# Reordering the self-attention unit of a transformer block, and moving one load and eight additions at the start of its feed-forward

## The chip, the cores and the metric

One core of a Trainium2 chip runs the whole program. The metric is the device time of one launch in microseconds. The granted TensorE clock was 0.99 of full speed over the span, so the core ran at its upper level (2.4 GHz) nearly all the time.

## The reference

The input x is (2, 1024, 256). The program computes one transformer block with residuals. S is 1024 tokens per batch, there are 16 heads of 64, the cross-attention context has 77 tokens.

```python
x = x + block(_layernorm(x), cond[:, None, :], ctx, ...)
x = x + ffn(_layernorm(x), w1, b1, w2, b2)

def block(x, t, context, ...):
    x = mha(adaln(x, t), itself, wq, wk, wv, wo, bo) + x      # self, softmax over 1024 keys
    x = mha(adaln(x, t), context, ...) + x                    # cross, softmax over 77 keys
    u = adaln(x, t) @ w1 + b1
    a, gate = jnp.split(u, 2, axis=-1)
    return a * gelu(gate) @ w2 + b2 + x
```

ffn is a two-layer network whose activations are rounded to 8 bits and whose weights are rounded to three values. The residual of the outer line needs the original x again, long after the kernel has overwritten it with the normalised one.

## The kernel before

Self-attention is worked in 16 units of two heads (8 head pairs, 2 batches), cross-attention in 16 units as well; then comes the gated feed-forward (`up`, `down`) interwoven with the quantised one.

A self-attention unit g has 16 chunks c0 to c15: c0 to c7 are the first head, c8 to c15 the second. A chunk is worked in four steps on four engines:

- `scores`: PE multiplies keys by queries for 256 keys and 512 queries, four matmuls of 512 columns, into one of two PSUM buffers. It waits until the exponentials of the chunk two before have been read out of that buffer.
- `exps`: ACT takes the exponential into one of four slots of `exps`. It waits until `values` of the chunk four before has finished (`exp_slots`), because that frees the slot.
- `rest`: POOL (DVE for c14) subtracts the bf16 part from the f32 exponential.
- `values`: PE multiplies both parts by the values, 24 short matmuls.

Ahead of a head's first chunk its row maxima are needed. `max` is one matmul of 512 columns on PE, read by a reduction on DVE (L1801); 16 of them make up a head. Then DVE makes the negated maximum (L1812), PE transposes it (`row`, L840), ACT copies it to f16 (L1189) and requests a small transfer of 2 KB into `head_operands` (L1191, on ACT's own queue). `scores` c0 waits for that transfer for head 0, `scores` c8 for head 1.

The queries and keys of the next unit are made in between: `q` 0, `q` 1, `k` 0, `k` 1 (six matmuls each, L810, copied by ACT L1178 and subtracted by DVE L1786), and `v` 0, `v` 1 (L820). These, the projections (`proj`, L787), the transposes of the normalised tokens (`normT`) and the two outputs (`out`, L844) all use one PSUM bank, so that each waits until DVE has finished with the one before it. Once `k` 1 is finished, SP requests six transfers (the restack, L676) that put queries and keys into `head_operands`, three for head 0 and three for head 1. The first `max` of the next unit (`max` 1,0,0) waits for head 0's three.

The order of all this is written by hand in the tuple `SELF_UNIT` for the fourteen units 1 to 14; units 0 and 15 have an order of their own. Entries are (kind, unit offset, which) for projections of heads and maxima, where ("max", 0, 1, 8) is the ninth maximum of head 1 of the same unit. Each engine runs its own share of this list strictly in order. `SELF_LAGS` moves a kind by some places on one engine alone. Three kinds of unit differ by their extra pieces: units 1 to 3 normalise tokens of batch 1 (`norm1`, `normT1`); units 4 to 7 and 12 to 14 have first-half projections (`projA`); units 8 to 11 have second-half projections (`projB`), the first of which stands right after the last maximum of head 1.

The two waits ahead of an exponential on ACT are these:

```python
act.wait_ge(s.scores, a.chunks * g + c + 1)
...
act.wait_ge(s.exp_slots, a.chunks * g + c + 1)
```

After the attention steps SP loads x again into `xs`, which lies over the first half of `head_operands` (L711). It waits for the scores of cross unit 14, the last that read this half, and for the last maximum-row transfer of unit 15. POOL adds `xs` to the residual (`add_x`, L1557), two tiles in each of steps 2 to 5 of the first pass of `up`, between the pieces that serve the last eight normalisations (`FF_STEPS`). The first reader of these sums is `residual` after the first `down`.

Of the kernel before, what the change touches and what calls it, by code (L numbers as in the profile page):

```python
# [16 lines left out]
ACT = mybir.ActivationFunctionType  # L17
# [12 lines left out]
TPB = S // P  # L30
NT = B * TPB
NP = H // 2
FC = F // P
# [7 lines left out]
CREDIT = 2  # L41
UNITS = B * NP
# [13 lines left out]


SELF_UNIT = (
    ("max", 0, 1, 8), ("scores", 1), ("rest", 0), ("max", 0, 1, 9), ("q", 1, 0), ("max", 0, 1, 10), ("slot", 0),
    ("rest", 1), ("scores", 2), ("values", 0), ("rest", 2), ("q", 1, 1), ("scores", 3), ("max", 0, 1, 11),  # L60
    ("slot", 1), ("slot", 2), ("values", 1), ("k", 1, 0), ("scores", 4), ("scores", 5), ("k", 1, 1),
    ("max", 0, 1, 12), ("rest", 3), ("max", 0, 1, 13), ("values", 2), ("rest", 4), ("rest", 5), ("scores", 6),
    ("max", 0, 1, 14), ("norm1", 0), ("slot", 3), ("max", 0, 1, 15), ("projB", 0), ("rest", 6), ("values", 3),
    ("row", 0, 1), ("rest", 7), ("v", 1, 0), ("slot", 4), ("scores", 7), ("slot", 5), ("values", 4),
    ("normT1", 0), ("values", 5), ("max", 1, 0, 0), ("max", 1, 0, 1), ("values", 6), ("scores", 8),
    ("max", 1, 0, 2), ("norm", 0), ("hi1", 0), ("slot", 6), ("max", 1, 0, 3), ("v", 1, 1), ("scores", 9),
    ("rest", 8), ("max", 1, 0, 4), ("max", 1, 0, 5), ("values", 7), ("normT", 0), ("slot", 7), ("projA", 0),
    ("max", 1, 0, 6), ("lo1", 0), ("slot", 8), ("rest", 9), ("norm1", 1), ("hi", 0), ("scores", 10),
    ("max", 1, 0, 7), ("values", 8), ("rest", 10), ("lo", 0), ("max", 1, 0, 8), ("scores", 11),
    ("max", 1, 0, 9), ("hi1", 1), ("max", 1, 0, 10), ("projB", 1), ("slot", 9), ("values", 9),  # L70
    ("max", 1, 0, 11), ("normT1", 1), ("scores", 12), ("rest", 11), ("max", 1, 0, 12), ("max", 1, 0, 13),
    ("slot", 10), ("projA", 1), ("lo1", 1), ("values", 10), ("norm", 1), ("max", 1, 0, 14), ("rest", 12),
    ("values", 11), ("normT", 1), ("hi", 1), ("slot", 11), ("slot", 12), ("scores", 13), ("max", 1, 0, 15),
    ("scores", 14), ("slot", 13), ("rest", 13), ("max", 1, 1, 0), ("row", 1, 0), ("values", 12),
    ("max", 1, 1, 1), ("lo", 1), ("rest", 14), ("scores", 15), ("values", 13), ("rest", 15), ("max", 1, 1, 2),
    ("max", 1, 1, 3), ("slot", 14), ("out", 0, 0), ("scores", 16), ("max", 1, 1, 4), ("values", 14),
    ("max", 1, 1, 5), ("values", 15), ("max", 1, 1, 6), ("max", 1, 1, 7), ("slot", 15), ("out", 0, 1),
    ("slot", 16))
SELF_LAGS = {"POOL": {"proj": 5, "norm1": 2, "lo": 1},
             "ACT": {"scores": -1, "row": 1, "hi": 2, "q": -2},  # L80
             "DVE": {"rest": -3, "v": -1, "k": 2}}
SELF_RESTS = (14,)
CROSS_UNIT = (
    ("normT", -1, 0), ("split", 0), ("out", -1, 0), ("out", -1, 1), ("max", 1, 0, 0), ("rest", 0),
# [59 lines left out]
class Schedule:  # L144
# [216 lines left out]
    def program(self, engine):  # L361

        lags = SELF_LAGS.get(engine, {}), LAGS.get(engine, {})
        at = self.self_at, self.cross_at
# [29 lines left out]
def build(nc, x, cond, ctx_in, w, out):  # L394
# [4 lines left out]
    FF_STEPS = schedule.feed_forward()  # L399
    es = ExitStack()  # L400
    with es:
# [116 lines left out]
        x_again, x_added, b1_loaded = sem("x_again"), sem("x_added"), sem("b1_loaded")  # L518
# [110 lines left out]
        def _(sp):  # L629
# [77 lines left out]
                    load(stage[:, 1, :], "attn2_wk", KC, stage_loaded[1])  # L707
            s = AT[1].sem
            sp.wait_ge(s.scores, AT[1].chunks * (UNITS - 1))
            sp.wait_ge(s.rows[1], 16 * UNITS + CREDIT)  # L710
            sp.dma_start(xs, x.rearrange("b (t p) d -> p (b t) d", p=P)).then_inc(x_again, 16)  # L711
            sp.wait_ge(s.o, CREDIT + 2 * UNITS)
            sp.dma_start(fb1, w["ffn_b1"].partition_broadcast(P)).then_inc(b1_loaded, 16)
# [720 lines left out]
        def _(pool):  # L1434
# [102 lines left out]
            def piece(st):  # L1537
                if st.kind == "rest":
                    rest(st.ai, st.g, st.c)
                elif st.kind == "proj" and st.what[1] == 1:  # L1540
                    n = (2 * st.ai + st.what[0]) * TPB + st.what[2]
                    rstd(n, n % 2, var_done)
                elif st.kind in ("norm", "norm1") and st.g >= TPB:
                    add_bias_rows(st.g)
                elif st.kind == "lo":
                    h_lo(st.g)
                elif st.kind == "split_low":
                    split_low(st.c, st.what)
                elif st.kind == "setup":
                    setup(st.what)  # L1550
# [4 lines left out]
            def add_x(t):  # L1555
                pool.wait_ge(biased, 2 * NT + t + 1)
                G.tensor_tensor(xr[:, t, :], xr[:, t, :], xs[:, t, :], ALU.add).then_inc(x_added, 1)  # L1557

            def steps(tc, f):
                for st in FF_STEPS.get((tc, f), ()):  # L1560
                    piece(st)

            for f in range(FC):
                steps(0, f)
                if f == 2:
                    pool.wait_ge(x_again, 16)
                if f in (2, 3, 4, 5):
                    add_x(2 * f - 4)
                    add_x(2 * f - 3)

            def front(g):
                t0, n = FRONT[g]
# [54 lines left out]


            steps(1, 0)
            steps(1, 1)  # L1630
            steps(1, 2)
# [532 lines left out]
```

## Time and profile before

| what | value |
|---|---|
| median of 3 runs | 1215.54 us (1212.58 to 1216.35) |
| the profiled execution: its time, its span | 1215.54 us, 1213.7 us |
| PE busy | 1115.4 us (92%) |
| DVE, POOL, ACT busy | 860.0, 694.3, 593.2 us |
| one self-attention unit, units 1 to 13 | 44.6 to 47.8 us |
| HBM traffic | 19 GB/s over the span |

The profiled execution took the median time; 1.8 us of it lie around the span. Times of rows are microseconds from the start of the span. PE instructions overlap, so what one costs is the distance from its start to the next one's start.

### The profile page before, as it was taken

The numbers are of one execution on the slowest core, as the hardware profiler recorded it, in microseconds if no ns is written. First come the engines' busy times: TensorE is split into PE (matmuls) and PEld (weight loads), VectorE is DVE, ScalarE is ACT, GpSimd is POOL, SyncE is SP. The second block draws the span as 40 slices with busy tenths as digits, with TensorE's granted clock in tenths as the row PEclk, the third lists the DMA queues.
The fourth block names the chain that finished last, engine by engine and source line by source line (L and its number), as shares of the span: only waits on it lengthen the run. The fifth ranks groups of instructions, "written<-read, shape, count | busy, mean of one in ns | idle before, by whom it ended". The sixth has DMA issues, their size and how long they took to land.

```text
span 1213.7 us, 30639 instructions
## 1 busy us (share of the span) xinstructions
PE 1115.4 (92%) x12732; PEld 730.1 (60%) x12739; DVE 860.0 (71%) x1685; ACT 593.2 (49%) x855; POOL 694.3 (57%) x641
## 2 busy tenths in 40 slices
PE   4789999999999999999999999898899979999996
PEld 1246666666656666657656666566566656756664
DVE  5567767667667567678676576858867876786876
ACT  3345445544454444544444445544544444257677
POOL 5656866756665667677675656345635643533433
PEclk9799999999999999999999999999999999999998
DMA  8240220220220201202202203122533343000001
GB/s 283 53 122 2 54 50 6 54 54 2 54 45 11 54 17 38 54 2 54 54 2 54 54 2 88 50 44 61 138 72 81 63 126 123 1 1 9 15 14 35
DMA packets 41854, 63.52 MB, mean 52 GB/s; under 512 B 11459, under 2 KB 22383, under 8 KB 41461
## 3 DMA queue, kind: packets, MB, share of 16 engines
q1 hardware_dynamic: 40413, 60.91, 19.9%
q8 instruction: 101, 1.65, 0.6%
q10 hardware_dynamic: 1304, 0.66, 0.2%
q14 instruction: 36, 0.29, 0.1%
HBM read 20.63 MB, written 2.10 MB: 19 GB/s over the span
## 4 chain that ended last, share of the span: by engine, by line
PE 65%; DVE 17%; DMA 5%; ACT 5%; issue 4%; SPq 3%; POOL 1%; DVEq 0%; ACTq 0%
PE outs L810 9%; PE scores L869 7%; PE scores L870 7%; PE mixed L831 7%; PE scores L931 5%; PE outs L787 4%; DVE maxes L1801 4%; PE outs L894 4%; PE outs L892 4%; PE outs L893 4%; PE outs L945 3%; PE outs L820 3%; SPq L676 3%; DVE exps_rest L1824 2%; DMA head_operands<-ctx_keys 2%
## 5 line engine op out<-in xcount | busy, mean ns | idle before, releaser
L1533 POOL TENSOR_TENSOR exps_rest<-exps 128x1024 f16<-128x1024 f32 (+1 forms) x297 | 512.7, 1732 | 313.9 <-ACT exps L1207 312.9
L1207 ACT ACTIVATE exps<-scores 128x1024 f32<-128x1024 f32 (+1 forms) x320 | 296.8, 937 | 262.9 <-PE scores L870 251.3
L1801 DVE TENSOR_REDUCE maxes<-mixed 128x1 f32<-128x512 f32 x512 | 334.4, 683 | 93.6 <-PE mixed L831 89.4
L892 PE MATMUL outs<-values,exps 128*128 128x65 f16 (+1 forms) x2176 | 226.8, 193 | 1.7 <-POOL exps_rest L1533 1.7
L893 PE MATMUL outs<-values,exps 128*128 128x64 f16 (+1 forms) x2176 | 226.8, 192 | 0.0
L894 PE MATMUL outs<-values,exps_rest 128*128 128x65 f16 (+1 forms) x2176 | 226.6, 194 | 0.0
L869 PE MATMUL scores<-head_operands 128*128 128x512 f16 (+1 forms) x576 | 218.4, 379 | 7.2 <-DMA head_operands<-neg_max_rows 6.8
L870 PE MATMUL scores<-head_operands 128*128 128x512 f16 (+1 forms) x576 | 218.2, 379 | 0.0
L893 PEld LDWEIGHTS outs<-values,exps 128*128 128x128 bf16 (+1 forms) x2176 | 200.4, 98 | 25.7
L892 PEld LDWEIGHTS outs<-values,exps 128*128 128x128 bf16 (+1 forms) x2176 | 201.5, 98 | 23.7 <-POOL exps_rest L1533 2.5
L894 PEld LDWEIGHTS outs<-values,exps_rest 128*128 128x128 f16 (+1 forms) x2176 | 200.4, 97 | 0.0
L831 PE MATMUL mixed<-head_operands 128*128 128x512 f16 x512 | 180.0, 388 | 18.2 <-DVE maxes L1801 9.8
L810 PE MATMUL outs<-hT,weights 128*128 128x512 f16 x492 | 123.7, 389 | 3.8 <-DVE qk_pairs L1786 2.4
L1786 DVE SCALAR_TENSOR_TENSOR qk_pairs<-outs,qk_pairs 128x512 f16<-128x512 f32 x82 | 56.4, 688 | 85.1 <-ACT qk_pairs L1178 85.1
L831 PEld LDWEIGHTS mixed<-head_operands 128*128 128x128 f16 x512 | 48.9, 97 | 80.4 <-DVE maxes L1801 36.4
L787 PE MATMUL outs<-weights,attn_outT 128*128 128x256 f16 x744 | 91.2, 273 | 0.1
L869 PEld LDWEIGHTS scores<-head_operands 128*128 128x128 f16 (+1 forms) x576 | 57.5, 100 | 50.9 <-issue 7.0
L870 PEld LDWEIGHTS scores<-head_operands 128*128 128x128 f16 (+1 forms) x576 | 57.7, 100 | 49.8
L931 PE MATMUL scores<-hT,weights 128*128 128x512 f16 x384 | 86.8, 379 | 0.0
L1178 ACT ACTIVATE qk_pairs<-outs 128x512 f16<-128x512 f32 x82 | 49.0, 597 | 76.1 <-PE outs L810 76.1
L810 PEld LDWEIGHTS outs<-hT,weights 128*128 128x128 f16 x492 | 45.6, 100 | 60.8 <-DVE attn_outT L1817 8.7
L787 PEld LDWEIGHTS outs<-weights,attn_outT 128*128 128x128 f16 x744 | 70.1, 98 | 11.0 <-DVE residual L1846 0.3
(200 smaller groups left out, 1590.5 us busy)
## 6 DMA issues: line engine op xcount, KB each, us to landing
head_operands<-qk_pairs SPq DMA_DIRECT2D x128, 256.0 KB, 4.5
head_operands<-qk_pairs SPq DMA_DIRECT2D x32, 128.0 KB, 2.5
stage<-in_L_xcond_ff_w_dram SPq DMA_DIRECT2D x3, 1024.0 KB, 5.3
residual<-in_x_dram SPq DMA_DIRECT2D x4, 512.0 KB, 9.8
stage<-in_L_ffn_w_dram SPq DMA_DIRECT2D x2, 1024.0 KB, 5.0
head_operands<-in_x_dram SPq DMA_DIRECT2D x1, 2048.0 KB, 9.3
out_dram<-out_tile SPq DMA_DIRECT2D x16, 128.0 KB, 1.7
attn_outT<-in_L_xcond_attn_wq_dram SPq DMA_DIRECT2D x1, 1024.0 KB, 8.3
```

The source lines that it names most:

```text
L787: last = mm(ITEM[bank][:, 0:D], OT[:, c, xh, t * P:(t + 1) * P], W[:, 3, wh, c * D:(c + 1) * D], start=(n_ == 0 and c == 4 * half), stop=( ...
L810: last = mm(m[:, 0:rhs.shape[-1]], W[:, 0 if kind == "q" else 1, wh, wc[c]], rhs, start=(n_ == 0 and c == 0), stop=(n_ == 2 and c == KC - 1))
L831: last = mm(m[:, :], hb[:, QS, t * P:(t + 1) * P], hb[:, KH, kh * HALF:(kh + 1) * HALF], start=True, stop=True)
L869: mm(o, kb[:, KH, :], hb[:, QS, :], start=True, stop=False)
L870: last = mm(o, kb[:, KL, :], hb[:, QM, :], start=False, stop=True)
L892: mm(o, eb[:, sl], vb[:, DH:VW], start=(kt == 0 and q == 0), stop=False, skip_group_check=True)
L893: mm(o[:, 0:DH], eb[:, sl], vb[:, 0:DH], start=False, stop=False, skip_group_check=True)
L894: last = mm(o, R[0:a.ks, slot, sl], vb[:, DH:VW], start=False, stop=(kt == a.kt - 1), skip_group_check=True)
L931: last = mm(SP_[f % 2][:, half * HALF:(half + 1) * HALF], WU[:, wh, k, half * F + f * P:half * F + (f + 1) * P], hT[:, xh, k, tc * HALF:(t ...
L1207: A(E[0:a.ks, c % RING, 0:n], SP_[c % 2][0:a.ks, 0:n], ACT.Exp, scale=SCALE).then_inc(s.exps, 1)
L1533: G.tensor_tensor(R[0:a.ks, c % RING, 0:n], e, e.bitcast(BF16).rearrange("p (n two) -> p n two", two=2)[:, :, 1], ALU.subtract).then_inc(s ...
L1801: V.tensor_reduce(mx[:, h, t, kh:kh + 1], m[:, :], AX_X, ALU.max).then_inc(s.maxed, 1)
```

## The change

In `SELF_UNIT` the lists hold the same entries in another order. On PE these places change in each of units 1 to 14: `max` 1,8 comes after `scores` 1 instead of before it; after `k` 0 the order is `max` 12, `scores` 4, `max` 13, `k` 1, `values` 2, `scores` 5, `scores` 6 instead of `scores` 4, `scores` 5, `k` 1, `max` 12, `max` 13, `values` 2, `scores` 6; `scores` 7 comes before `values` 3, `row` and `v` 0 instead of after them; `projA` 1 stands one `max` earlier, and two `normT1` stand a little elsewhere. `SELF_LAGS` is shortened. On ACT the exponential of c7 therefore stands before the copy of the maximum row, `k` 1 before the exponential of c5, and `hi` before that of c10. On POOL the variance step of `projB` 0 stands before the subtraction of c7, and `lo` before that of c10.

SP's load of x no longer waits for the maximum-row transfer of cross unit 15. POOL does its first eight `add_x` in one go, ahead of all the pieces of the first pass.

```diff
--- before.py
+++ after.py
@@ -56,29 +56,28 @@
 
 
 SELF_UNIT = (
-    ("max", 0, 1, 8), ("scores", 1), ("rest", 0), ("max", 0, 1, 9), ("q", 1, 0), ("max", 0, 1, 10), ("slot", 0),
-    ("rest", 1), ("scores", 2), ("values", 0), ("rest", 2), ("q", 1, 1), ("scores", 3), ("max", 0, 1, 11),
-    ("slot", 1), ("slot", 2), ("values", 1), ("k", 1, 0), ("scores", 4), ("scores", 5), ("k", 1, 1),
-    ("max", 0, 1, 12), ("rest", 3), ("max", 0, 1, 13), ("values", 2), ("rest", 4), ("rest", 5), ("scores", 6),
-    ("max", 0, 1, 14), ("norm1", 0), ("slot", 3), ("max", 0, 1, 15), ("projB", 0), ("rest", 6), ("values", 3),
-    ("row", 0, 1), ("rest", 7), ("v", 1, 0), ("slot", 4), ("scores", 7), ("slot", 5), ("values", 4),
-    ("normT1", 0), ("values", 5), ("max", 1, 0, 0), ("max", 1, 0, 1), ("values", 6), ("scores", 8),
-    ("max", 1, 0, 2), ("norm", 0), ("hi1", 0), ("slot", 6), ("max", 1, 0, 3), ("v", 1, 1), ("scores", 9),
-    ("rest", 8), ("max", 1, 0, 4), ("max", 1, 0, 5), ("values", 7), ("normT", 0), ("slot", 7), ("projA", 0),
-    ("max", 1, 0, 6), ("lo1", 0), ("slot", 8), ("rest", 9), ("norm1", 1), ("hi", 0), ("scores", 10),
-    ("max", 1, 0, 7), ("values", 8), ("rest", 10), ("lo", 0), ("max", 1, 0, 8), ("scores", 11),
-    ("max", 1, 0, 9), ("hi1", 1), ("max", 1, 0, 10), ("projB", 1), ("slot", 9), ("values", 9),
-    ("max", 1, 0, 11), ("normT1", 1), ("scores", 12), ("rest", 11), ("max", 1, 0, 12), ("max", 1, 0, 13),
-    ("slot", 10), ("projA", 1), ("lo1", 1), ("values", 10), ("norm", 1), ("max", 1, 0, 14), ("rest", 12),
-    ("values", 11), ("normT", 1), ("hi", 1), ("slot", 11), ("slot", 12), ("scores", 13), ("max", 1, 0, 15),
-    ("scores", 14), ("slot", 13), ("rest", 13), ("max", 1, 1, 0), ("row", 1, 0), ("values", 12),
-    ("max", 1, 1, 1), ("lo", 1), ("rest", 14), ("scores", 15), ("values", 13), ("rest", 15), ("max", 1, 1, 2),
-    ("max", 1, 1, 3), ("slot", 14), ("out", 0, 0), ("scores", 16), ("max", 1, 1, 4), ("values", 14),
-    ("max", 1, 1, 5), ("values", 15), ("max", 1, 1, 6), ("max", 1, 1, 7), ("slot", 15), ("out", 0, 1),
-    ("slot", 16))
-SELF_LAGS = {"POOL": {"proj": 5, "norm1": 2, "lo": 1},
-             "ACT": {"scores": -1, "row": 1, "hi": 2, "q": -2},
-             "DVE": {"rest": -3, "v": -1, "k": 2}}
+    ("scores", 1), ("rest", 0), ("max", 0, 1, 8), ("max", 0, 1, 9), ("q", 1, 0), ("max", 0, 1, 10), ("slot", 0),
+    ("rest", 1), ("scores", 2), ("rest", 2), ("values", 0), ("q", 1, 1), ("scores", 3), ("max", 0, 1, 11),
+    ("slot", 1), ("slot", 2), ("slot", 3), ("values", 1), ("k", 1, 0), ("max", 0, 1, 12), ("scores", 4),
+    ("rest", 3), ("max", 0, 1, 13), ("k", 1, 1), ("values", 2), ("scores", 5), ("scores", 6), ("rest", 4),
+    ("rest", 5), ("max", 0, 1, 14), ("norm1", 0), ("max", 0, 1, 15), ("projB", 0), ("scores", 7), ("rest", 6),
+    ("values", 3), ("row", 0, 1), ("v", 1, 0), ("slot", 4), ("slot", 5), ("values", 4), ("values", 5),
+    ("max", 1, 0, 0), ("max", 1, 0, 1), ("normT1", 0), ("slot", 6), ("values", 6), ("scores", 8), ("rest", 7),
+    ("max", 1, 0, 2), ("norm", 0), ("hi1", 0), ("max", 1, 0, 3), ("v", 1, 1), ("scores", 9), ("rest", 8),
+    ("max", 1, 0, 4), ("max", 1, 0, 5), ("values", 7), ("projA", 0), ("normT", 0), ("slot", 7),
+    ("max", 1, 0, 6), ("slot", 8), ("lo1", 0), ("norm1", 1), ("hi", 0), ("scores", 10), ("max", 1, 0, 7),
+    ("values", 8), ("rest", 9), ("lo", 0), ("max", 1, 0, 8), ("scores", 11), ("rest", 10), ("max", 1, 0, 9),
+    ("hi1", 1), ("max", 1, 0, 10), ("projB", 1), ("slot", 9), ("values", 9), ("normT1", 1), ("max", 1, 0, 11),
+    ("scores", 12), ("slot", 10), ("rest", 11), ("max", 1, 0, 12), ("projA", 1), ("max", 1, 0, 13),
+    ("slot", 11), ("lo1", 1), ("values", 10), ("norm", 1), ("max", 1, 0, 14), ("rest", 12), ("values", 11),
+    ("normT", 1), ("scores", 13), ("hi", 1), ("slot", 12), ("max", 1, 0, 15), ("scores", 14), ("slot", 13),
+    ("rest", 13), ("max", 1, 1, 0), ("row", 1, 0), ("values", 12), ("max", 1, 1, 1), ("lo", 1), ("rest", 14),
+    ("scores", 15), ("values", 13), ("rest", 15), ("max", 1, 1, 2), ("max", 1, 1, 3), ("slot", 14),
+    ("out", 0, 0), ("scores", 16), ("max", 1, 1, 4), ("values", 14), ("max", 1, 1, 5), ("values", 15),
+    ("max", 1, 1, 6), ("max", 1, 1, 7), ("slot", 15), ("out", 0, 1), ("slot", 16))
+SELF_LAGS = {"POOL": {"proj": 5, "norm": -2},
+             "ACT": {"scores": -1, "row": 1},
+             "DVE": {"rest": -4}}
 SELF_RESTS = (14,)
 CROSS_UNIT = (
     ("normT", -1, 0), ("split", 0), ("out", -1, 0), ("out", -1, 1), ("max", 1, 0, 0), ("rest", 0),
@@ -707,7 +706,6 @@
                     load(stage[:, 1, :], "attn2_wk", KC, stage_loaded[1])
             s = AT[1].sem
             sp.wait_ge(s.scores, AT[1].chunks * (UNITS - 1))
-            sp.wait_ge(s.rows[1], 16 * UNITS + CREDIT)
             sp.dma_start(xs, x.rearrange("b (t p) d -> p (b t) d", p=P)).then_inc(x_again, 16)
             sp.wait_ge(s.o, CREDIT + 2 * UNITS)
             sp.dma_start(fb1, w["ffn_b1"].partition_broadcast(P)).then_inc(b1_loaded, 16)
@@ -1556,17 +1554,16 @@
                 pool.wait_ge(biased, 2 * NT + t + 1)
                 G.tensor_tensor(xr[:, t, :], xr[:, t, :], xs[:, t, :], ALU.add).then_inc(x_added, 1)
 
+            pool.wait_ge(x_again, 16)
+            for t in range(TPB):
+                add_x(t)
+            for f in range(FC):
+                for st in FF_STEPS.get((0, f), ()):
+                    piece(st)
+
             def steps(tc, f):
-                for st in FF_STEPS.get((tc, f), ()):
+                for st in FF_STEPS[tc, f]:
                     piece(st)
-
-            for f in range(FC):
-                steps(0, f)
-                if f == 2:
-                    pool.wait_ge(x_again, 16)
-                if f in (2, 3, 4, 5):
-                    add_x(2 * f - 4)
-                    add_x(2 * f - 3)
 
             def front(g):
                 t0, n = FRONT[g]
```

## Rows read from the trace of the kernel before

**Rows 1.** The page: busy time of each engine (share of the span, count).

```profile
PE 1115.4 (92%) x12732; PEld 730.1 (60%) x12739; DVE 860.0 (71%) x1685; ACT 593.2 (49%) x855; POOL 694.3 (57%) x641
```

**Rows 2.** Window of one unit, unit 5: us, busy by engine, clock, DMA share.

```profile
288.83:335.43 46.60, 45.05 (x592) 29.36 (x589) 31.05 (x53) 21.45 (x27) 28.34 (x16) 1.00 0.16 36
```

**Rows 3.** Waits, 106 to 712 us: waiter, releaser, total us, times, longest.

```profile
PE mixed L840 <- DVE neg_max L1812: 6.1, 9, 0.7
```

**Rows 4.** Timeline of PE in a plain unit (start us, length us).

```profile
304.09 1.46 PE L810 MATMUL outs<-hT,weights 128*128 128x512 f16 x6
305.38 0.38 PE L869 MATMUL scores<-head_operands 128*128 128x512 f16 x1
...
307.11 1.46 PE L810 MATMUL outs<-hT,weights 128*128 128x512 f16 x6
...
310.43 0.72 PE L831 MATMUL mixed<-head_operands 128*128 128x512 f16 x2
...
312.56 0.27 PE L840 MATMUL mixed<-identf,neg_max 128*8 128x128 f32 x1 [0.68 <-DVE neg_max L1812]
...
314.00 0.38 PE L869 MATMUL scores<-head_operands 128*128 128x512 f16 x1
...
316.33 0.59 PE L831 MATMUL mixed<-head_operands 128*128 128x512 f16 x2
...
317.49 0.38 PE L869 MATMUL scores<-head_operands 128*128 128x512 f16 x1
```

**Rows 5.** Timeline of DVE in the same unit.

```profile
306.21 0.69 DVE L1786 SCALAR_TENSOR_TENSOR qk_pairs<-outs,qk_pairs 128x512 f16<-128x512 f32 x1 [1.81 <-ACT qk_pairs L1178]
...
309.43 0.68 DVE L1786 SCALAR_TENSOR_TENSOR qk_pairs<-outs,qk_pairs 128x512 f16<-128x512 f32 x1
310.02 2.11 DVE L1801 TENSOR_REDUCE maxes<-mixed 128x1 f32<-128x512 f32 x3
```

**Rows 6.** Timeline of ACT in the same unit.

```profile
312.86 0.27 ACT L1189 ACTIVATE neg_max_rows<-mixed 8x128 f16<-8x128 f32 x1 [1.21 <-PE mixed L840]
313.16 0.63 ACTq L1191 DMA_DIRECT2D head_operands<-neg_max_rows  x1
...
315.06 1.02 ACT L1207 ACTIVATE exps<-scores 128x1024 f32<-128x1024 f32 x1 [0.27 <-PE scores L870]
```

**Rows 7.** Timeline of PE in a unit with a second-half projection.

```profile
448.56 1.46 PE L810 MATMUL outs<-hT,weights 128*128 128x512 f16 x6
...
452.45 1.47 PE L787 MATMUL outs<-weights,attn_outT 128*128 128x256 f16 x12
...
454.49 0.27 PE L840 MATMUL mixed<-identf,neg_max 128*8 128x128 f32 x1
...
459.42 0.38 PE L869 MATMUL scores<-head_operands 128*128 128x512 f16 x1
```

**Rows 8.** The chain that ended last: transfers (request at, us to landing).

```profile
86.40 3.07 DMA head_operands<-neg_max_rows
...
358.04 5.96 DMA head_operands<-qk_pairs
...
407.57 4.62 DMA head_operands<-neg_max_rows
```

**Rows 9.** The same chain at the end of cross-attention.

```profile
1000.20 1.67 DMA head_operands<-neg_max_rows
1001.86 0.14 issue
```

**Rows 10.** Timeline of ACT at the end of cross-attention.

```profile
997.73 0.59 ACT L1207 ACTIVATE exps<-scores 77x512 f32<-77x512 f32 x1 [2.71 <-PE scores L870]
```

**Rows 11.** Timeline of SP (transfer requests) at the same place.

```profile
1002.94 0.37 SPq L711 DMA_DIRECT2D head_operands<-in_x_dram  x1
```

**Rows 12.** Timeline of POOL after its last cross-attention subtraction.

```profile
1021.22 0.19 POOL L1467 TENSOR_TENSOR var_eps<-mean_var,eps_col 128x1 f32<-128x1 f32 x1 [12.10 <-DVE mean_var L1695]
```

**Rows 13.** Lines: the additions of x (busy us, mean ns).

```profile
L1557 POOL TENSOR_TENSOR residual<-residual,head_operands 128x256 f32<-128x256 f32 x16 | 14.1, 898 | 0.0
```

## The prediction

> **What bounds the kernel now.** I read the page first. PE is busy for 1115.4 us of the 1213.7, and DVE, the next, for 860 [rows 1]. Then I read windows, one for each self-attention unit, because the change touches fourteen of them: in unit 5 PE is busy for 45.05 of 46.60 us at the full granted clock, DVE for 31, POOL for 28 [rows 2]. So PE sets the pace, and an order can only give back the gaps between its instructions, some 1.5 us in this unit. The waits say what the gaps are. The largest with one name stands ahead of the maximum row's transpose: 6.1 us in nine of these units [rows 3]. The others are shorter and stand where the order doesn't change. Last I read the timelines of one unit on PE, ACT and DVE, since what matters in a reordering is distance: how long after its producer an instruction now comes.
>
> **Costs on PE**, from starts in [rows 4]. Two `scores` take 307.11 - 305.38 = 1.73, one 0.86. Two `values` take 316.33 - (314.00 + 0.86) = 1.47, one 0.73. `q` or `k` takes 1.29, `row` with `v` 314.00 - 312.56 = 1.44, two maxima 317.49 - 316.33 - 0.73 = 0.43.
>
> **The stretch that changes** runs from `k` 0 to `scores` c8. Before: 317.49 - 304.09 = 13.40 us [rows 4]. The work in it is 12.4. The missing 1.0 is the wait for the row: 310.43 + 0.43 + 0.73 = 311.59, but `row` starts at 312.56, since DVE's three reductions run until 312.13 [rows 5]. In the new order c7's `scores` (0.86) stands in this gap. That is the gain on offer: at most 0.97 in each of the ten units without `projB`. Three things are late next.
>
> *First, `k` 1.* It shares its bank with `k` 0, whose reader on DVE ends at 306.21 + 0.69 = 306.90, 2.81 after `k` 0 started [rows 5]. Before, two `scores` stood between them and `k` 1 came after 3.02 with no wait. Now `k` 0, two maxima and one `scores` make 1.29 + 0.43 + 0.86 = 2.58. With about 0.1 from DVE's end to PE's start, `k` 1 comes after 2.91 and PE waits 0.33. So of the 0.43 us of work moved out of this distance, 0.1 is gained, in every unit.
>
> *Second, the row itself, in plain units.* From `k` 1: `values` 2 at 1.29, `scores` 5 at 2.02, 6 at 2.88, the two maxima at 3.74, `scores` 7 at 4.17, `values` 3 at 5.03, `row` at 5.76. DVE starts a reduction some 0.4 after its matmul, two take 1.4 (three took 2.11), and from there to `row` it was 0.43 [rows 4, 5]: 5.97. So the wait shrinks from 0.97 to 0.2. `scores` c8 would follow after `row` and `v`, two `values`, two maxima, one `values`: 5.95 + 1.44 + 1.47 + 0.43 + 0.73 = 10.0.
>
> *Third, and this decides, the row's transfer.* On ACT the exponential of c7 now stands ahead of the row's copy. It needs the slot that `values` 3 frees. `values` 3 starts at 5.03 and its last matmul ends 0.9 later, so the exponential runs from 5.95 to 6.97 (1.02 long), the copy (0.27) ends at 7.2, and the transfer is requested at 7.25 [rows 6]. Before it was requested at 313.16 - 307.11 = 6.05. That is 1.2 us later, while `scores` c8 is wanted 0.4 earlier. How long it takes to land no row of this place shows; it is bounded. In quieter surroundings, at 1000.20, it takes 1.67 [rows 9]; at 86.40, behind the requests of the first unit's restack, it took 3.07; the slowest in the chain's list, at 407.57, took 4.62 [rows 8]. In this unit it took at most 317.49 - 313.16 = 4.33, since PE didn't wait. The new place has the restack in flight as well, so it is nearest to the 3.07 row; somewhat more, since head 1's transfers are then in full swing: I take 3.4, with 1.67 and 4.62 as ends. From landing to PE it is 0.14 [rows 9]. So `scores` c8 starts at 7.25 + 3.4 + 0.14 = 10.8, not at 10.0, and the stretch takes 2.91 + 10.8 = 13.7 against 13.4: **+0.3 in a plain unit.**
>
> The Trainium skill (DMA: Bandwidth & Descriptors, "Queues, rings and completion order") has each DMA engine take turns between queues, but lets a semaphore's increment land only after all earlier writes of that engine, whichever queue they came from. The gap between 1.67 and 3.07 to 4.62 agrees; by this rule a request that comes later among the restack's own ends with them, which is the rival "slow row" below.
>
> **By kind of unit.**
> - Units 4, 5, 7, 13: +0.3 each, 1.2.
> - Units 1 to 3: a pair of transposes more stands ahead of c8 in both orders, so c8 is due later anyway and the later landing costs nothing more: 0.
> - Units 6, 12, 14: here the restack was late (5.96, and two more such rows in the chain) [rows 8], so the first `max` of the next unit and all behind it waited for that, and the row is hidden under it. `k` 1 comes 0.1 earlier, and its reader on DVE no longer queues behind a maximum's reduction: it started 309.43 - 307.11 = 2.32 after `k` 1, where that of `k` 0 took 306.21 - 304.09 = 2.12 [rows 4, 5]. Some -0.3 each, -0.9.
> - Units 8 to 11: a projection (454.49 - 452.45 - 0.73 = 1.31) stood already in the gap, so there was nothing to gain [rows 7]. From `k` 1: `scores` 7 at 3.96 + 0.21 + 1.31 = 5.48, `values` 3 at 6.34, ending 7.24, the exponential until 8.26, the request at 8.56, `scores` c8 at 12.1; 15.0 from `k` 0. Before: 459.42 - 448.56 + 3.02 = 13.88 [rows 7]. **+1.1 each, 4.5.**
> - Late rows: the 4.62 row is one [rows 8]. I let three of the fourteen be late by 1.2, of which the old order hid all but 0.2 to 0.4: +3.0.
>
> Sum: 1.2 - 0.9 + 4.5 + 3.0 = **+7.8 us**.
>
> **Edits priced at nothing.** `max` 8 behind `scores` 1: both fit in the 1.3 us before `q` 0, which waits for the `out` bank either way. `projA` 1 one `max` earlier, `normT1` two places later: their bank is free for microseconds. `k` 1's copy, `hi` and `lo` ahead of exponentials or subtractions on ACT and POOL: a chunk's `values` come over 5 us after its `scores`, and exponential and subtraction take some 4 of these; if that cover failed it would cost up to 1 us in units 8 to 11.
>
> **The load and the additions.** The load can now go out when `scores` c3 of cross unit 14 has ended, about 997.7 (its exponential starts at 997.73) [rows 10], instead of at 1002.94 [rows 11]. It lands five microseconds earlier. POOL is done with attention at 1009.1 and idle until 1021.22, 12.1 us [rows 12]; eight additions of 0.9 take 7.2 [rows 13] and end at 1016.4, ahead of the first piece that they now precede. So the additions are hidden and, being no one's wait before, give nothing. What the earlier load meets is the row transfer requested at 1000.20, for which PE waits [rows 9]. It took 1.67; among bulk traffic 3.07 to 4.62 was seen, so the cost is 0 to 2.9. I take 0.5, near the low end, because a single transfer, requested 2.5 us before, is in its way, not six.
>
> **Total.** +7.8 + 0.5 = +8.3, less some rounding for gaps further on that may absorb a little: +8. The profiled execution took 1215.54, its span 1213.7; it is the median of the three. 1215.5 + 8 = **1223.5 us**.
>
> **Rivals.**
> - *Quick row* (faster): the row lands within 2.6 us of its request, as in quiet surroundings. Then c8 follows the work: 2.91 + 10.0 = 12.9 in plain units and units 1 to 3, -0.5 in seven, -0.9 for the three with a late restack, and 2.9 + 11.2 = 14.1 in units 8 to 11, +0.2 each. In all -3.6, and +0.5 for the load: **1212**. The sign turns at a mean landing time of 3.4 - 5.3 / 11 = 2.9, 5.3 being the forecast without late rows and 11 the units that feel the row. For it speaks the 1.67 row, against it that both rows under a restack are over 3. Chance 0.15.
> - *Nearly a draw*: 3.07 as in the first unit and no late ones: eleven units by 0.33 less, 4.8 - 3.6 with 4.8 the sum without late rows, plus 0.5: **1217**. Chance 0.2.
> - *Slow row*: the request lands with the last of the restack, 4.62 everywhere: 4.8 + 11 x 1.2 + 0.5 = +18.5, **1234**. Chance 0.08.
> - *The load hits the cross row* for the full 2.9 on top of the forecast: **1226**. Chance 0.07.
>
> My forecast has 0.5. No measurement of this kernel tells less than about 0.3% (3.6 us) from no change. Slower: 0.5 + 0.08 + 0.07 = 0.65; same 0.2; faster 0.15. The range goes from the quick row, 1211, to just short of the slow one, 1233.
>
> **What would show it.** In the profile after: PE waits at `k` 1 for DVE's `qk_pairs`, 0.3 in each of fourteen units. The wait of `row` for `neg_max` falls from 0.7 to 0.2 or less. On ACT the row's copy starts as the exponential of c7 ends, 7 us after `k` 1 (8.3 in units 8 to 11). PE's `scores` wait for `neg_max_rows` in most units, 0.8 to 1 each. Units 8 to 11 grow by 1, the others hardly. POOL's eight additions end before 1021 plus the shift. I am wrong if the row's transfer lands within 3 us of its request, or if ACT doesn't hold the copy behind the exponential.

## The result, and the profile after

| | before | after |
|---|---|---|
| median | 1214.06 us (1209.12 to 1216.35, 4 runs) | 1232.77 us (1229.49 to 1235.52, 4 runs) |
| profiled execution: time, span | 1215.54, 1213.7 us | 1229.98, 1228.2 us |
| granted TensorE clock over the span | 0.990 | 0.985 |

The changed kernel is slower: ratio 1.0167, 95% interval 1.0134 to 1.0201, or 18.7 us. The forecast was 1223.5 us, 8 slower. The two profiled executions differ by 14.4 us; the other 4.3 us lie in which execution was profiled (1.5 above its median before, 2.8 below it after).

In the changed kernel the lines have moved up by two or three: L869 is L867, L840 is L838, L831 is L829, L1191 is L1189, L1207 is L1205, L1801 is L1798, L1786 is L1783, L676 is L675, L711 is L709, L1557 is L1555.

The page after, busy time and the group of `scores` (busy and mean, then the idle time ahead of it):

```profile
PE 1120.0 (91%) x12732; PEld 733.3 (60%) x12739; DVE 860.9 (70%) x1685; ACT 592.0 (48%) x855; POOL 691.8 (56%) x641
...
L867 PE MATMUL scores<-head_operands 128*128 128x512 f16 (+1 forms) x576 | 219.7, 381 | 24.4 <-DMA head_operands<-neg_max_rows 23.9
```

The work is nearly the same as in [rows 1]. The idle time isn't: 24 us of PE ahead of `scores` end with a maximum row's transfer. The waits after, of 106 to 724 us:

```profile
PE scores L867 <- DMA head_operands<-neg_max_rows: 15.8, 13, 2.4
```

The wait of [rows 3], `row` for `neg_max`, 6.1 us in nine units, is not in this list any more. In its place stand 15.8 us, in all thirteen units of the stretch. One plain unit, unit 5, shows how. PE, then DVE, then ACT:

```profile
307.66 1.46 PE L808 MATMUL outs<-hT,weights 128*128 128x512 f16 x6
...
310.53 1.47 PE L808 MATMUL outs<-hT,weights 128*128 128x512 f16 x6
...
316.42 0.27 PE L838 MATMUL mixed<-identf,neg_max 128*8 128x128 f32 x1
...
321.93 0.38 PE L867 MATMUL scores<-head_operands 128*128 128x512 f16 x1 [1.22 <-DMA head_operands<-neg_max_rows]
```

```profile
309.78 0.69 DVE L1783 SCALAR_TENSOR_TENSOR qk_pairs<-outs,qk_pairs 128x512 f16<-128x512 f32 x1 [1.82 <-ACT qk_pairs L1176]
...
316.10 0.17 DVE L1809 TENSOR_REDUCE neg_max<-maxes 128x8 f32<-128x16 f32 x1
```

```profile
316.58 1.02 ACT L1205 ACTIVATE exps<-scores 128x1024 f32<-128x1024 f32 x1 [1.01 <-PE outs L892]
317.50 0.25 ACT L1187 ACTIVATE neg_max_rows<-mixed 8x128 f16<-8x128 f32 x1
317.78 0.64 ACTq L1189 DMA_DIRECT2D head_operands<-neg_max_rows  x1
```

Against [rows 4 to 6]: `k` 1 comes 2.87 us after `k` 0 (3.02), as DVE ends with `k` 0 at 310.47. `row` comes 5.89 after `k` 1 (5.45) and waits 0.1. On ACT the row's copy starts as the exponential of c7 ends, and its transfer is requested 7.25 after `k` 1 (6.05). It lands 4.02 later, and PE goes on 0.14 after that. The stretch takes 14.27 us (13.40).

The transfers in the chain of the changed kernel (request at, us to landing), those of units 5, 6, 7, 8, 10 and of the end of cross-attention:

```profile
317.78 4.02 DMA head_operands<-neg_max_rows
...
365.27 3.96 DMA head_operands<-neg_max_rows
...
412.70 4.71 DMA head_operands<-neg_max_rows
...
462.18 3.85 DMA head_operands<-neg_max_rows
...
558.30 5.03 DMA head_operands<-neg_max_rows
...
1009.61 5.16 DMA head_operands<-neg_max_rows
```

Thirteen of them, one for each of units 1 to 13, stand in the chain now; before, the only one of these units was the late one at 407.57 [rows 8]. The whole stretch `k` 0 to `scores` c8, by kind of unit, from the starts on PE:

| units | before | after | difference | forecast |
|---|---|---|---|---|
| 4, 5, 7, 13 | 13.52 13.40 13.82 13.41 | 14.25 14.28 14.97 14.20 | +3.6 | +1.2 |
| 1, 2, 3 | 14.48 13.65 13.72 | 15.23 14.26 14.92 | +2.6 | 0 |
| 6, 12, 14 | 14.58 14.68 14.39 | 14.21 14.26 14.25 | -0.9 | -0.9 |
| 8 to 11 | 13.88 14.20 13.88 13.88 | 15.41 15.16 16.59 15.34 | +6.7 | +4.5 |
| all | 195.5 | 207.3 | **+11.8** | +7.8, with 3.0 for late rows |

The table hides one thing in the row of units 6, 12 and 14. Before, the first `max` of the next unit waited 1.0, 1.1 and 0.8 us there for a late restack. After, units 3 and 14 have such a wait (1.2 and 1.0 us) and units 6 and 12 have none; in these two PE waits for the row, 1.2 and 1.3 us. So the -0.9 was met, but not for the reason that the forecast gave.

The end of cross-attention, on SP, PE and the windows of 1010 to 1025 us (columns as in [rows 2]):

```profile
1007.14 0.37 SPq L709 DMA_DIRECT2D head_operands<-in_x_dram  x1
```

```profile
1014.91 0.62 PE L867 MATMUL scores<-head_operands 128*77 128x512 f16 x1 [5.31 <-DMA head_operands<-neg_max_rows]
1015.32 0.63 PE L868 MATMUL scores<-head_operands 128*77 128x512 f16 x1
...
1020.34 1.48 PE L785 MATMUL scores<-weights,attn_outT 128*128 128x256 f16 x12
1021.65 0.38 PE L867 MATMUL scores<-head_operands 128*77 128x512 f16 x1
```

```profile
1010.00:1015.00 5.00, 0.09 (x1) 0.12 (x2) 0.47 (x2) 0.27 (x1) 0.00 (x0) 0.81 1.05 357
1015.00:1020.00 5.00, 5.00 (x27) 3.23 (x28) 1.99 (x4) 2.38 (x4) 1.04 (x1) 0.51 0.28 89
1020.00:1025.00 5.00, 4.65 (x75) 4.04 (x73) 2.64 (x9) 1.19 (x3) 4.08 (x5) 1.00 0.00 0
```

The load goes out 2.5 us ahead of the cross row and fills the DMA engines (share 1.05, 357 GB/s). The row takes 5.16 us instead of 1.67 [rows 9], and PE stands still for 5.31. Then the granted clock is at its lower level (0.51, 1.2 GHz), and a `scores` matmul takes 0.62 to 0.63 until 1020, 0.38 after it. Between the landmarks of the two profiles this is +3.8 us up to `scores` c0 of unit 15 and +1.9 from there to c3. The kernel before, from c0 to the projection:

```profile
1002.00 0.38 PE L869 MATMUL scores<-head_operands 128*77 128x512 f16 x1 [1.81 <-DMA head_operands<-neg_max_rows]
...
1005.47 1.48 PE L787 MATMUL scores<-weights,attn_outT 128*128 128x256 f16 x12
```

That profile is the exception, though. In all seven profiles below in which the load keeps its wait, the clock falls here too, after waits of 1.8 to 2.3 us, and c0 to c3 takes 5.9 to 6.4 us; it took 4.8 in the kernel before and takes 6.7 in the changed one. So most of the +1.9 isn't the load's.

So the 14.4 us of the profiles are, within rounding: self-attention +11.5, cross-attention up to unit 14 -2.4, the cross row +3.8, the slow clock behind it +1.9, feed-forward -0.3. The -2.4 isn't put down to the change: the kernel with the load alone altered (below), which runs the same attention as before, has -3.1 there. POOL, last:

```profile
1023.95 5.50 POOL L1555 TENSOR_TENSOR residual<-residual,head_operands 128x256 f32<-128x256 f32 x8
1036.08 0.19 POOL L1465 TENSOR_TENSOR var_eps<-mean_var,eps_col 128x1 f32<-128x1 f32 x1 [6.63 <-DVE mean_var L1692]
```

The eight additions end 6.6 us ahead of the piece they now precede.

### The profile page after: what moved, and what is told of

Same layout as the page of the kernel before. It is cut to its first block, busy times and chain, and to the rows that moved or that the text cites. A ratio compares the mean times of both kernels' runs of the same rounds, so it can differ in the third digit from the quotient of the medians.

```text
span 1228.2 us, 30638 instructions
## 1 busy us (share of the span) xinstructions
PE 1120.0 (91%) x12732; PEld 733.3 (60%) x12739; DVE 860.9 (70%) x1685; ACT 592.0 (48%) x855; POOL 691.8 (56%) x641
## 4 chain that ended last, share of the span: by engine, by line
PE 65%; DVE 15%; DMA 7%; ACT 6%; issue 5%; SPq 2%; POOL 0%; ACTq 0%; DVEq 0%
PE outs L808 9%; PE scores L867 7%; PE scores L868 7%; PE mixed L829 6%; PE scores L929 6%; PE outs L785 5%; DMA head_operands<-neg_max_rows 5%; PE outs L943 3%; PE outs L892 3%; PE outs L890 3%; PE outs L891 3%; DVE maxes L1798 3%; DVE exps_rest L1821 2%; PE outs L818 2%; SPq L675 2%
## 5 line engine op out<-in xcount | busy, mean ns | idle before, releaser
L1205 ACT ACTIVATE exps<-scores 128x1024 f32<-128x1024 f32 (+1 forms) x320 | 296.8, 936 | 282.2 <-PE scores L868 252.4
L1798 DVE TENSOR_REDUCE maxes<-mixed 128x1 f32<-128x512 f32 x512 | 334.0, 683 | 81.5 <-PE mixed L829 77.9
L867 PE MATMUL scores<-head_operands 128*128 128x512 f16 (+1 forms) x576 | 219.7, 381 | 24.4 <-DMA head_operands<-neg_max_rows 23.9
L829 PE MATMUL mixed<-head_operands 128*128 128x512 f16 x512 | 180.3, 388 | 20.0 <-DVE maxes L1798 13.2
L1783 DVE SCALAR_TENSOR_TENSOR qk_pairs<-outs,qk_pairs 128x512 f16<-128x512 f32 x82 | 56.6, 690 | 98.8 <-ACT qk_pairs L1176 98.8
L867 PEld LDWEIGHTS scores<-head_operands 128*128 128x128 f16 (+1 forms) x576 | 57.7, 100 | 72.8 <-issue 26.0
L829 PEld LDWEIGHTS mixed<-head_operands 128*128 128x128 f16 x512 | 49.1, 98 | 78.3 <-DVE maxes L1798 34.5
```

The source lines that it names most:

```text
L829: last = mm(m[:, :], hb[:, QS, t * P:(t + 1) * P], hb[:, KH, kh * HALF:(kh + 1) * HALF], start=True, stop=True)
L867: mm(o, kb[:, KH, :], hb[:, QS, :], start=True, stop=False)
L1205: A(E[0:a.ks, c % RING, 0:n], SP_[c % 2][0:a.ks, 0:n], ACT.Exp, scale=SCALE).then_inc(s.exps, 1)
L1798: V.tensor_reduce(mx[:, h, t, kh:kh + 1], m[:, :], AX_X, ALU.max).then_inc(s.maxed, 1)
```

## The experiments

My theory was: the order costs what the late request of the row costs, the load costs what it does to the cross row, the additions nothing. The rivals: the load costs most of it, or the rest of the new order does.

**The load's wait put back into the changed kernel.**

```diff
             sp.wait_ge(s.scores, AT[1].chunks * (UNITS - 1))
+            sp.wait_ge(s.rows[1], 16 * UNITS + CREDIT)
             sp.dma_start(xs, x...)
```

> The changed kernel with one line put back: the load of x waits again for the maximum-row transfer of cross unit 15. Theory (the load delays that unit's two row transfers, PE then stands 5.3 us and runs at half clock for a few us behind it): PE's wait of 5.3 us falls to 1.8, the clock stays at full speed there, and the kernel is 5 to 7 us faster than the changed one, so 9 to 13 us slower than the kernel before. Rival (the whole loss is in the self-attention units, the long wait only takes up time that would be lost later): within 2 us of the changed kernel.

Measured: 1229.03 us (1226.76 to 1234.72), ratio to the kernel before 1.0120 (1.0095 to 1.0146). Its cross row is quick again:

```profile
1012.44 1.69 DMA head_operands<-neg_max_rows
```

So about 0.5% of the 1.67% is the load's, though the two intervals overlap; most of the loss stays. PE's wait fell to 1.84 us as expected; the kernel is 14.6 us slower than the kernel before, a little more than the 9 to 13 expected. The clock didn't stay at full speed: the first `scores` behind the wait took 0.56 to 0.63 us here as well.

**The additions put back into their old places in the changed kernel.**

```diff
-            pool.wait_ge(x_again, 16)
-            for t in range(TPB):
-                add_x(t)
...
             for f in range(FC):
-                for st in FF_STEPS.get((0, f), ()):
-                    piece(st)
+                steps(0, f)
+                if f == 2:
+                    pool.wait_ge(x_again, 16)
+                if f in (2, 3, 4, 5):
+                    add_x(2 * f - 4)
+                    add_x(2 * f - 3)
```

> The changed kernel with POOL's eight additions in their old places, everything else as changed. Theory (they are hidden in either place): within 1.5 us of the changed kernel, 17 to 20 us slower than the kernel before. Rival (additions in one go hold up POOL's variance steps or slow DVE beside them): 2 us or more faster than the changed kernel.

Measured: 1235.17 us (1230.38 to 1243.92), ratio 1.0176 (1.0142 to 1.0209), no different from the whole change within the noise (1.0134 to 1.0201 there; 20.9 us by the median, a little above the 17 to 20 expected). The rival, 2 us or more faster, didn't show. The additions are hidden in both places.

**The kernel before, with the load's wait alone taken out.**

```diff
-            sp.wait_ge(s.rows[1], 16 * UNITS + CREDIT)
```

> The kernel before with only the load's wait taken away. Theory: the row transfers of cross unit 15 take 5 us instead of 1.7, PE stands 5.3 us instead of 1.8, and the kernel is 4 to 7 us slower than before. Rival (the collision needs the shifted timing of the new order, as the row and the load meet only there): 0 to 1.5 us slower.

Measured: 1217.25 us (1214.05 to 1224.27), ratio 1.0024 (1.0006 to 1.0043), that is 2.9 us, between the theory's 4 to 7 and the rival's 0 to 1.5. The collision is the whole one, without the new order. The chain, the wait on PE and the windows:

```profile
994.95 5.00 DMA head_operands<-neg_max_rows
```

```profile
1000.08 0.62 PE L868 MATMUL scores<-head_operands 128*77 128x512 f16 x1 [5.15 <-DMA head_operands<-neg_max_rows]
```

```profile
995.00:1000.00 5.00, 0.00 (x0) 0.00 (x0) 0.77 (x3) 0.27 (x1) 0.00 (x0) 0.87 1.03 353
1000.00:1005.00 5.00, 4.92 (x26) 3.34 (x27) 1.94 (x4) 2.20 (x4) 1.04 (x1) 0.50 0.36 115
```

Its two steps are +3.7 and +2.1 us against the profile of the kernel before. The sum is above the 0.7 to 5.2 us that the interval allows. But some 1.3 of the second step come without the load: the kernel before with the restack held (below), whose load waits as before, shows the lower clock at the same place.

```profile
995.38 0.38 PE L871 MATMUL scores<-head_operands 128*77 128x512 f16 x1 [2.08 <-DMA head_operands<-neg_max_rows]
...
998.05 0.63 PE L871 MATMUL scores<-head_operands 128*77 128x512 f16 x1
...
1000.17 1.48 PE L789 MATMUL scores<-weights,attn_outT 128*128 128x256 f16 x12
```

From c0 to c3 the four profiles with the early load take 6.7 us on average, the seven with the wait and the lower clock 6.0. That leaves 0.7 for the load there, and 3.7 + 0.7 = 4.4 us in all, inside the interval.

**The new order and lags alone.** The kernel before with `SELF_UNIT` and `SELF_LAGS` of the changed one.

> The kernel before with only the new order and lags of the self-attention units. Theory (the maximum row's transfer is requested 1.2 us later and takes 4 us): PE waits for it in every one of the fourteen units, c8's scores come 0.6 to 0.9 us later from k 0 in plain units and 1.0 to 1.6 us later in units 8 to 11, and the kernel is 9 to 13 us slower than before. Rival (the order costs half of that, the rest of the loss is the load's): 4 to 6 us slower.

Measured: 1230.26 us (1223.06 to 1238.12), ratio 1.0131 (1.0096 to 1.0167), 15.9 us, more than the 9 to 13 expected. `k` 0 to `scores` c8 sums to 206.2, 10.7 more than before, so 5 us of the median are not in these distances. The waits have nearly the same line as the whole change:

```profile
PE scores L868 <- DMA head_operands<-neg_max_rows: 14.0, 13, 1.7
```

The order carries most of the loss, and the two parts add up about: 1.31% and 0.24% against 1.67%.

**The new order, with ACT copying the row ahead of c7's exponential.** Nothing else is moved.

```diff
             st = self.steps[i]
             kind = st.what[0] if st.kind == "item" else st.kind
+            if engine == "ACT" and st.ai == 0 and st.g in range(1, UNITS - 1) and st.kind == "item" and st.what == ("row", 1):
+                return i - 4.5
```

> The order-only kernel (new order of the self-attention units, load as before) with one thing more: on ACT the copy and request of head 1's maximum row stand ahead of the exponential of c7. Theory (the exponential in front of the copy is what costs): the request leaves 6.5 us after k 1 instead of 7.25 (7.7 instead of 8.55 in units 8 to 11), c8's scores come 0.9 us earlier in each unit, and the kernel is within 3 us of the kernel before. Rival (PE's own new order costs it, the wait for k 0's bank and the moved scores): it stays 10 us or more slower than before.

Measured: 1218.74 us (1213.37 to 1224.82, 12 runs), ratio 1.0033 (1.0018 to 1.0048). One copy of 0.27 us with its request, moved ahead of one exponential, takes back 12 of the 16 us. 4.0 us (2.2 to 5.8) remain. ACT in unit 5, and the waits:

```profile
315.67 0.27 ACT L1190 ACTIVATE neg_max_rows<-mixed 8x128 f16<-8x128 f32 x1 [1.16 <-PE mixed L841]
315.96 0.63 ACTq L1192 DMA_DIRECT2D head_operands<-neg_max_rows  x1
316.69 1.03 ACT L1208 ACTIVATE exps<-scores 128x1024 f32<-128x1024 f32 x1 [0.76 <-ACT neg_max_rows L1190]
```

```profile
PE scores L870 <- DMA head_operands<-neg_max_rows: 1.8, 5, 0.8
```

The request goes out 6.49 after `k` 1 in plain units, it lands 3.6 to 3.7 later (4.5 and 4.9 in two late ones), and the wait of PE falls from 14.0 to 1.8 us. The stretch sums to 193.9: 12.3 less than with the order alone, as the medians have it (11.9), and 1.6 less than in the kernel before. So in the distances there was a gain on offer, which the late copy spent several times over; in the median it doesn't show.

**The new order, with head 1's restack held until the row's copy is done.** It asks what makes the landing slow.

```diff
+                    if ai == 0 and g and h:
+                        sp.wait_ge(s.row, CREDIT + 2 * g)
                     for dst, src in moves:
                         sp.dma_start(dst, src).then_inc(s.heads[h], 16)
```

> The order-only kernel with SP holding the three restack transfers of head 1 until ACT has copied the maximum row. Theory (the row takes 4 us to land because it shares the engines with head 1's transfers): it lands 1.7 to 2.3 us after its request, PE no longer waits for it, k 0 to c8's scores takes 12.9 to 13.1 us in plain units and 14.1 in units 8 to 11, and the kernel is 5 to 9 us faster than before. Rival (head 0's transfers or the request's place alone make the 4 us): landing stays above 3.3 us and the kernel stays 10 us or more slower than before.

Measured: 1222.1 us (1218.79 to 1224.56), ratio 1.0057 (1.0041 to 1.0073), 6.9 us slower than before. The landing is 3.1 in most units, 3.4 in two and 4.1 in one:

```profile
318.00 3.11 DMA head_operands<-neg_max_rows
```

I had expected a landing of 1.7 to 2.3 and a kernel 5 to 9 us faster than before; both are misses, and the rival's bounds (above 3.3, 10 us or more slower) weren't met either. Head 1's three requests now go out from the same moment on as the row's, instead of the first two 2.4 and 1.1 us ahead of it. That takes away 0.9 of the 4.0 us; the other 1.4 above the quiet 1.67 don't come from head 1 being ahead. The stretch sums to 195.5, the same as before.

**The same hold in the kernel before, and with the row copied first.**

> The kernel before with the same hold on head 1's transfers alone. Theory: the three units that waited 1.1 us for head 0's transfers and the three with a late row no longer do: 2 to 4 us faster than before. Rival (these late landings come from head 0's own transfers, and the row was hidden anyway): within 1.5 us of before.

> Both: the row's copy ahead of c7's exponential and head 1's transfers held until then. Theory: the row is off the path in either way, so it is equal to the kernel with the hold alone within 1.5 us, 5 to 9 us faster than before. Rival (the two waits add up): a further 3 us or more faster than that.

Measured: 1214.46 us, ratio 0.9999 (0.9985 to 1.0014), and 1214.71 us, ratio 1.0005 (0.9983 to 1.0027), 12 runs each. The sums in their profiles are 191.8 and 191.5, 4 us less than before, but the medians don't show it. Neither beats the kernel before: the 2 to 4 and the 5 to 9 us that I had expected are misses. Nor does the hold shorten the landing in plain units here: 3.3 to 3.9 when the row is requested at 6.05 (one late at 4.7), 3.6 to 3.9 at 6.49 (one late at 4.5).

**The new order, with c7's `scores` back behind `v`.** The exponential of c7 then comes after the row's copy by the list itself.

```diff
-    ("rest", 5), ..., ("projB", 0), ("scores", 7), ("rest", 6), ("values", 3), ("row", 0, 1), ("v", 1, 0), ("slot", 4),
+    ("rest", 5), ..., ("projB", 0), ("rest", 6), ("values", 3), ("row", 0, 1), ("v", 1, 0), ("scores", 7), ("slot", 4),
```

> The kernel before with the new order and the new lags, but c7's scores stand behind v again, so that on ACT the exponential of c7 no longer precedes the row's copy; load and additions as before. Theory (the late row's request is the cost): the row waits for DVE's reductions again as in the kernel before, about 1 us, and is requested 6.0 to 6.2 us after k 1 (7.5 or so less in units 8 to 11), landing in 3.3 to 3.7; k 0 to scores c8 takes about 13.8 in plain units and 14.0 in units 8 to 11, the fourteen sum to 195 to 198 against 195.5 before and 206 in the new order. Time 1214 + 1 to 5 = 1215 to 1219. Rival (the rest of the new order, k 1 between maxima and the other places and lags, carries the cost): 1226 or more.

Measured: 1216.72 us (1213.56 to 1222.29), ratio 1.0022 (1.0002 to 1.0043), inside the 1215 to 1219 expected. The gap of the kernel before is back and the new wait is almost gone (PE in unit 5; waits):

```profile
315.27 0.27 PE L839 MATMUL mixed<-identf,neg_max 128*8 128x128 f32 x1 [0.80 <-DVE neg_max L1811]
```

```profile
PE mixed L839 <- DVE neg_max L1811: 7.6, 10, 0.8
PE scores L868 <- DMA head_operands<-neg_max_rows: 0.4, 2, 0.2
```

The sum is 196.3. The row is requested 6.49 after `k` 1 in plain units (6.0 to 6.2 expected) and 6.84 in units 8 to 11. Everything else in the new order costs 2.7 us by the median (0.2 to 5.2): this one place carries most of the loss.

**The whole change, with the row copied first.** The edit is that of the row copied first, above.

> The whole change, with one thing altered: in units 1 to 14 ACT copies the second head's maximum row, and requests its transfer, ahead of the exponential of c7. Theory (two separate costs, the late request in the order and the load on the cross row): the order's cost falls as in the run with the new order alone, from about +16 to +4.5, and the load adds its +3; 1214 + 7.5 = about 1221 to 1223, cross row still 5 us. Rival (the costs overlap, so that the load costs nothing beside the order): 1218 to 1219. Rival (the load beside the additions costs more than alone): 1225 or more.

Measured: 1220.2 us (1216.86 to 1224.75), ratio 1.0044 (1.0026 to 1.0061), that is 5.3 us, where the theory said 7.5 and the rival of overlapping costs 4 to 5; the timed runs don't decide between them. The cross row is as slow as in the whole change:

```profile
999.29 5.38 DMA head_operands<-neg_max_rows
```

With the load there are now four pairs that differ in it alone: 0.47% (whole change against its wait put back), 0.36% (against the order alone, the additions being free), 0.24% and 0.11%. Their mean is 0.3%, 3.6 us. Each alone is uncertain by 0.2 to 0.5%, and the second and the fourth are not clear of nothing.

## Why the prediction was too small

The direction held, and so did the path: on ACT the late copy, then its transfer, then PE's wait. Two sizes were wrong, and both are landing times of the row's transfer. Two reasons were wrong as well: the one given for units 6, 12 and 14, and the one for a cheap load.

- **`k` 1 and DVE**: 2.91 forecast, 2.87 measured in every unit but the first. **The row's wait**: 0.2 forecast, 0.1 measured. **The request**: 7.25 and 8.56 after `k` 1 forecast, 7.25 and 8.55 measured. These came out of distances in rows, and held to 0.1 us.
- **The landing time was the mis-sized term**: 3.4 forecast, 4.0 measured in plain units, 3.6 to 3.85 in units 8 to 11, with three late ones, 4.66, 4.71 and 5.03. With 4.0 the prediction's own sum gives 2.9 + 7.25 + 4.0 + 0.14 = 14.3 for a plain unit, and units 2, 4, 5, 6, 12, 13 and 14 show 14.20 to 14.28. The 0.6 us in units 1 to 5, 7 and 13 and some 0.3 in units 8 to 11 make 5.4; less the 1.1 by which late rows cost less than forecast, that is about the missing 4 us: 11.8 instead of 7.8. Units 1 to 3, priced at nothing because c8 was due late there, are in it: their cover was 13.65 - 13.40 = 0.25 us deep and the landing went past it.
- **Units 6, 12 and 14**: -0.9 forecast and measured, in part by luck. The forecast had the row hidden under a late restack. In units 6 and 12 the restack wasn't late this time, and the row's landing set the 14.2 us, as in a plain unit.
- **Late rows**: 3.0 forecast for three; three came, above their neighbours by 0.7, 0.7 and 1.3. Three late ones had already cost 0.8 before, so 1.9 are new.
- **The load was the second mis-sized term**: 0.5 forecast, +3.8 and +1.9 in the profile. The single transfer of 2 MB was taken as less in the way than six small ones; at 353 to 357 GB/s it was more. My bound of 2.9 came from rows under a restack, and 5.16 lies outside. The second part, the clock, was not in the prediction at all; by the profiles of the other kernels about 0.7 of the 1.9 is the load's. In the timed runs the load costs 3.6 us.
- **The additions**: nothing forecast, nothing measured. They took 0.69 us each instead of 0.9.
- **The rivals.** "Slow row" gave 1234, nearly the time measured, but by a landing of 4.62 everywhere and 0.5 for the load, which the runs don't show. "The load hits the cross row" happened, and larger. "Quick row" and "nearly a draw" needed a landing below 3.1.
- **What stays open.** The distances explain 11.8 us and the load 3.6 to 4.5, 15.4 to 16.3 of 18.7. In every kernel whose load waits, the median lies 2 to 7 us above what the distances say: +15.9 against +10.7 with the order alone, +4.0 against -1.6 with the row first, +6.9 against 0 with head 1 held, -0.1 against -3.7 and +0.6 against -4.0 in the other two with the hold, +2.7 against +0.8 with c7's `scores` back. In most of these runs the profiled execution was the fastest or among the fastest of its kernel, and the executions differ in how long the clock is low (25 to 64 us of the span in the profiles). Why these 2 to 7 us are in the medians and not in the distances wasn't settled.

**Why 4.0: the landing depends on where the request falls among the restack's transfers.** The distances from `k` 1 in units 2, 4, 5, 6, 12 and 13 (the row's landing without two slower ones of the third kernel), from the trace's requests and landings:

| kernel | row requested | row landed | head 1's first and second restack transfer landed |
|---|---|---|---|
| before | 6.05 | 9.3 to 9.4 | 10.1 to 11.0, 11.3 to 12.0 |
| new order, row first | 6.49 | 10.1 to 10.2 | 9.9 to 10.2, 11.1 to 11.9 |
| new order, head 1 held | 7.25 | 10.3 to 10.4 | 10.3 to 11.2, 11.5 to 12.2 |
| after | 7.25 | 11.2 to 11.3 | 9.9 to 10.7, 11.1 to 11.7 |

Head 1's first two transfers land 0.7 to 1.9 us apart. Before, the row landed ahead of head 1's first; requested 0.44 later, with the first; requested 1.2 later, with the second. So 1.2 us of delay cost 1.9 us at the landing. It is a step and not a slope. In units 8 to 11 a row requested at 6.53 (kernel before, its late one apart) lands at 10.2 to 10.3, near head 1's first. One requested at 6.84 (c7's `scores` back) lands at 11.3 to 11.4, and one requested at 7.70 (row first) at 11.4 to 11.5, both near head 1's second (11.1 to 11.7). What decides with which transfer a row lands no run here shows; holding head 1 helped at 7.25 and not at 6.05 or 6.49. The restack's requests on SP, in unit 5 of the changed kernel:

```profile
313.38 5.74 SPq L675 DMA_DIRECT2D head_operands<-qk_pairs  x6
```

The row's request at 317.78 falls near the end of this stretch, between the fifth and the last. The prediction took the late request and the landing time as two independent numbers, and took the second, with 0.3 more, from a row at 86.40 in another unit. That request had stood 1.6 us behind the last of its restack's six, and not among them. That choice is the step that failed: 3.4 us forecast, 4.0 measured. The Trainium skill (DMA: Bandwidth & Descriptors, "Queues, rings and completion order") has a semaphore's increment land only after all earlier writes of that engine, across its queues. The trace agrees in part. Eight of the row's nine increments arrive 3.0 to 4.0 us after the request in unit 5, where in quiet the same eight arrive after 1.6 to 1.7; but before the change the row landed ahead of a restack transfer that had been requested 1.0 us earlier.

## What to carry to other kernels

Before you move an instruction up on the engine that bounds the kernel, look at what moves with it on the others: here one exponential got ahead of a 0.27 us copy on a queue that is strictly in order, and the copy fed a transfer for which PE then waited. Price a small transfer by what is in flight at its new time, not by its duration in another place: here a request 1.2 us later landed 1.9 us later. And before you call an earlier bulk load free, look for a short transfer that someone waits for beside it: here 2 MB ahead of 2 KB made PE wait 3.5 us longer.

## What the runs showed that was not expected

- A 2 KB transfer takes 1.67 us in quiet, 3.3 under the restack when it is requested 6.05 us after `k` 1, 3.7 at 6.49, 4.5 at 6.84, 4.0 at 7.25, 3.6 to 3.8 at 7.70, late ones apart, and 5.0 to 5.4 when requested 2.5 us behind a 2 MB load.
- After PE had stood idle for 5.3 us the granted clock was 0.51 in the next 5 us. With the order alone the idle time was 2.30 us, and the clock fell too, for a shorter stretch; with 1.8 us it stayed at the upper level in the kernel before (1.81) and fell in four others (1.81 to 1.86). What decides between the two no row here shows. From the kernel with the order alone:

```profile
1015.89 0.62 PE L868 MATMUL scores<-head_operands 128*77 128x512 f16 x1 [2.30 <-DMA head_operands<-neg_max_rows]
...
1019.22 0.38 PE L868 MATMUL scores<-head_operands 128*77 128x512 f16 x1
...
1020.44 1.48 PE L786 MATMUL scores<-weights,attn_outT 128*128 128x256 f16 x12
```

From `scores` c0 to the projection it took 4.55 us, in the changed kernel 1020.34 - 1014.91 = 5.43, and 3.47 in the kernel before, at the full clock. The low clock therefore costs 1.1 to 2.0 us in these two. The first 1.1 need neither the load nor the order: the kernel before with head 1 held took 1000.17 - 995.38 = 4.79.
